# A value product on four 32-column tiles, and a key up-projection with the weights stationary

### What is the reference?

```python
# cross-attention: 16 heads of 32, 64 queries, 1024 keys for each of 2 batches
scores = jnp.einsum('bhnd,bhld->bhnl', q, k) * inv_sqrt_d + mask[:, None]
attn = jax.nn.softmax(scores, axis=-1)
o = jnp.einsum('bhnl,bhld->bhnd', attn, v)
return _w8a8_linear(o.transpose(0, 2, 1, 3).reshape(B, N, C), wo, bo)

# latent attention: 16 heads of 128, latent width 128
kv_c = x @ Wkd.T + bkd
k_cnt = (kv_c @ Wku.T + bku).reshape(b, s, H, DH)
v = (kv_c @ Wvu.T + bvu).reshape(b, s, H, DH)
```

### What was edited?

The value product gives each of the four heads a 32-column tile of its own, with only that head's 64 query columns streaming. Its output is 128 channels x 64 queries, so the copy, the transposes back and the division change shape: the division is one multiply over 64 partitions, with the inverted row sums of the two heads of a pair laid side by side. The key up-projection makes the weights the stationary operand and streams the 128 tokens, so that its output is already the transposed key; it writes `tps` directly, and ScalarE's copies and TensorE's transposes of the keys are gone.

```diff
-        ot = [tmp[:, P * i:P * (i + 1)] for i in range(2)]
+        ot = [tmp[:, P * i:P * i + S] for i in range(2)]
...
-                copy(ot[i % 2], pvp[:, P * (i % 4):P * (i % 4 + 1)]).then_inc(ot_r, 1)
+                copy(ot[i % 2], pvp[:, S * (i % 4):S * (i % 4 + 1)]).then_inc(ot_r, 1)
...
-            for j in range(4):
-                up_stage(j)
             value_evac(0)
...
-                c = slice(b * NPAIR + j0, b * NPAIR + j1)
-                r = slice(16 + b * NPAIR + j0, 16 + b * NPAIR + j1)
                 v.wait_ge(e_done, b * NPAIR + j1)
-                link(nc.vector.reciprocal(rsum[:, r], rsum[:, c]))
+                pairs = lg[0:S, b, :].rearrange("p (j two) -> p j two", two=2)
+                for t in range(2):
+                    nc.vector.reciprocal(pairs[:, j0:j1, t], rsum[S * t:S * (t + 1), b * NPAIR + j0:b * NPAIR + j1]).then_inc(rs_inv, 1)
+                v.wait_ge(rs_inv, 2 * (b + (j0 > 0) + 1))
                 v.wait_ge(ot_mm, b * 4 + j1 // 2)
-                pv4 = misc[:, :].rearrange("p (j two d) -> p j two d", j=NPAIR, two=2)
-                o4 = ob[:, :].rearrange("p (j two d) -> p j two d", j=NPAIR, two=2)
-                for t in range(2):
-                    rr = slice(S * t, S * (t + 1))
-                    nc.vector.tensor_tensor(o4[S * b:S * (b + 1), j0:j1, t, :], pv4[rr, j0:j1, t, :],
-                                            rsum[rr, r].unsqueeze(2).to_broadcast([S, j1 - j0, XD]),
-                                            ALU.mult).then_inc(o_done, 1)
+                c = slice(2 * XD * j0, 2 * XD * j1)
+                nc.vector.tensor_tensor(ob[S * b:S * (b + 1), c].rearrange("p (h d) -> p h d", d=XD),
+                                        misc[0:S, c].rearrange("p (h d) -> p h d", d=XD),
+                                        lg[0:S, b, 2 * j0:2 * j1].unsqueeze(2).to_broadcast([S, 2 * (j1 - j0), XD]),
+                                        ALU.mult).then_inc(o_done, 1)
...
                 for t in range(8):
-                    for h2 in range(2):
-                        last = nc.tensor.matmul(pvp[64 * h2:64 * (h2 + 1), P * g:P * (g + 1)],
-                                                vbuf[b][:, t, P * g + 64 * h2:P * g + 64 * (h2 + 1)],
-                                                ptbuf[h2][:, P * t:P * (t + 1)], start=t == 0, stop=t == 7)
+                    for h in range(4):
+                        d = slice(XD * h, XD * (h + 1))
+                        last = nc.tensor.matmul(pvp[d, S * g:S * (g + 1)], vbuf[b][:, t, P * g + XD * h:P * g + XD * (h + 1)],
+                                                ptbuf[h // 2][:, P * t + S * (h % 2):P * t + S * (h % 2 + 1)],
+                                                start=t == 0, stop=t == 7, tile_position=(0, XD * h))
...
-                nc.tensor.transpose(misc[:, P * (i % 4):P * (i % 4 + 1)], ot[i % 2], ident[:, :]).then_inc(ot_mm, 1)
+                nc.tensor.transpose(misc[0:S, P * (i % 4):P * (i % 4 + 1)], ot[i % 2], ident[:, :]).then_inc(ot_mm, 1)
...
+            def key_up(j):
+                if j >= 2:
+                    pe.wait_ge(up_out, j - 1)
+                for i in range(HG):
+                    d = slice(512 * j + P * i, 512 * j + P * (i + 1))
+                    last = mm3(tps[j % 2][:, P * i:P * (i + 1)], split(where[WKU_Q], lambda t: t[:, d]),
+                               split(cT, lambda t: t[:, 0, :]), True, True)
+                last.then_inc(up_t, 1)
+
             wait_item(WKU_Q)
             for j in range(4):
-                if j >= 2:
-                    pe.wait_ge(up_nat, j - 1)
-                last = mm3(up_ps[j % 2], split(cT, lambda t: t[:, 0, :]),
-                           split(where[WKU_Q], lambda t: t[:, 512 * j:512 * (j + 1)]), True, True)
-                last.then_inc(up_mm, 1)
-                if j:
-                    up_transposes(j - 1)
+                key_up(j)
```

More of the change, by code:

```diff
@@ L129, in build @@
         small = sb("small", [P, 64])
-        ot = [tmp[:, P * i:P * (i + 1)] for i in range(2)]
+        ot = [tmp[:, P * i:P * i + S] for i in range(2)]
         pick = [small[:, 40 + i:41 + i] for i in range(2)]
-        rsum = sb("rsum", [P, 32])
+        rsum = sb("rsum", [P, 16])
         nmax = sb("nmax", [P, 32])
@@ L194, in build @@
         proj_mm, k_out, v_out = sem("proj_mm"), sem("k_out"), sem("v_out")
-        ot_r, ot_mm = sem("o_transposed_out"), sem("o_back_mm")
+        rs_inv, ot_r, ot_mm = sem("row_sums_inverted"), sem("o_transposed_out"), sem("o_back_mm")
         k_lo, q_hi, w_scaled, pick_set = sem("k_low_out"), sem("q_high"), sem("w_scaled"), sem("pick_set")
@@ L259, in build @@
         freed = [(proj_mm, n) for n in (last_c[0], last_k, last_v, last_c[1], last_c[2], last_c[3])]
-        freed += [(down_mm, 1), (kr_mm, 1), (kr_mm, 2), (qr_mm, 1), (qr_mm, 2), (up_mm, 4), (vu_mm, 4)]
-        freed += [(up_mm, 5 + j) for j in range(4)] + [(wo_mm, j + 1) for j in range(4)]
+        freed += [(down_mm, 1), (kr_mm, 1), (kr_mm, 2), (qr_mm, 1), (qr_mm, 2), (up_t, 4), (vu_mm, 4)]
+        freed += [(up_mm, 1 + j) for j in range(4)] + [(wo_mm, j + 1) for j in range(4)]
         block = ctx.enter_context(nc.Block())
@@ L596, in up_stage @@
             def up_stage(n):
-                act.wait_ge(up_mm, n + 1)
-                if n >= 2:
+                act.wait_ge(up_mm, n - 3)
+                if n >= 6:
                     act.wait_ge(up_t, n - 1)
@@ L962, in _ @@
             cut = 2 * XD * (NPAIR - 2)
-            v.wait_ge(o_done, 4)
+            v.wait_ge(o_done, 2)
             link(nc.vector.tensor_reduce(small[:, 54:55], ob[:, 0:cut], AX.X, ALU.max, apply_absolute_value=True))
@@ L967, in _ @@
             attend_out(1, NPAIR - 2, NPAIR)
-            v.wait_ge(o_done, 6)
+            v.wait_ge(o_done, 3)
             link(nc.vector.tensor_reduce(small[:, 55:56], ob[:, cut:D], AX.X, ALU.max, apply_absolute_value=True))
@@ L1330, in back @@
                 if i == 4:
+                    pe.wait_ge(o_done, 1)
+                if i == 7:
                     pe.wait_ge(o_done, 2)
-                if i == 7:
-                    pe.wait_ge(o_done, 4)
-                nc.tensor.transpose(misc[:, P * (i % 4):P * (i % 4 + 1)], ot[i % 2], ident[:, :]).then_inc(ot_mm, 1)
+                nc.tensor.transpose(misc[0:S, P * (i % 4):P * (i % 4 + 1)], ot[i % 2], ident[:, :]).then_inc(ot_mm, 1)
             part(16)
@@ L1464, in up_transposes @@
             def up_transposes(n):
-                pe.wait_ge(up_nat, n + 1)
-                if n >= 2:
-                    pe.wait_ge(up_out, n - 1)
+                pe.wait_ge(up_nat, n - 3)
+                pe.wait_ge(up_out, n - 1)
                 for t in range(4):
@@ L1488, in _ @@
                 last.then_inc(vu_mm, 1)
-                if j == 0:
-                    up_transposes(3)
             def query_up(j):
@@ L1493, in query_up @@
                 wait_item(q)
-                pe.wait_ge(up_nat, j + 3)
+                if j >= 2:
+                    pe.wait_ge(up_nat, j - 1)
                 for k in range(QT):
```

### What does the profiler show before the change?

One profiled execution on the slowest core, in us unless ns is written; L12 is line 12 of the kernel. 1 busy time (PEld: TensorE's weight loads), 2 busy tenths in 40 slices (PEclk: granted clock), 3 DMA queues, 4 the chain that ended last, 5 costly groups with the idle time before them and its releaser, 6 DMA issues.

```text
span 343.2 us, 5177 instructions
## 1 busy us (share of the span) xinstructions
PE 324.2 (94%) x1988; PEld 273.5 (80%) x1988; DVE 257.9 (75%) x400; ACT 202.5 (59%) x287; POOL 27.6 (8%) x46
## 2 busy tenths in 40 slices
PE   8999999999999899979999798988899999999995
PEld 8878778778777677668876697778799999999993
DVE  2799834655353736746689989789999999999984
ACT  4636533134335427741467688466687987978871
POOL 1200000000011000542200200121000000000000
PEclk9999999999999999999999999999999999999999
DMA  6999301300004200231984579474589899899000
GB/s 198 411 373 286 125 2 31 125 0 1 2 0 124 92 2 0 94 125 40 343 303 157 169 275 386 182 258 172 218 317 395 326 390 370 323 392 365 24 2 31
DMA packets 17544, 63.71 MB, mean 186 GB/s; under 512 B 2128, under 2 KB 2256, under 8 KB 15600
## 3 DMA queue, kind: packets, MB, share of 16 engines
q1 hardware_dynamic: 16832, 61.02, 48.2%
q0 software_dynamic: 688, 2.36, 2.3%
HBM read 63.11 MB, written 0.26 MB: 185 GB/s over the span
## 4 chain that ended last, share of the span: by engine, by line
PE 70%; DVE 19%; ACT 5%; issue 3%; DMA 2%; POOL 0%; DVEq 0%; ACTq 0%; POOLq 0%
PE proj L1179 10%; PE proj L1181 9%; PE proj L1180 9%; PE pvp L1613 6%; DVE hl L738 5%; PE pvp L1323 4%; PE sps L1301 4%; PE tps L1311 3%; PE sps L1179 3%; PE sps L1181 3%; PE pvp L1617 3%; PE sps L1180 3%; ACT hl L442 2%; PE pvp L1237 2%; DMA raw<-in_wqu 2%
## 5 line engine op out<-in xcount | busy, mean ns | idle before, releaser
L442 ACT ACTIVATE hl<-raw 128x2048 fp32r<-128x2048 f32 (+3 forms) x39 | 55.8, 1431 | 22.3 <-PE proj L1181 11.5
L442 ACT ACTIVATE hl<-area 128x1408 fp32r<-128x1408 f32 (+2 forms) x39 | 52.3, 1370 | 4.7 <-PE tps L1181 4.7
L1179 PE MATMUL proj<-hl 128*128 128x512 f32 x128 | 52.2, 408 | 0.1
L1181 PE MATMUL proj<-hl 128*128 128x512 f32 x128 | 50.0, 391 | 0.0
L1180 PE MATMUL proj<-hl 128*128 128x512 f32 x128 | 49.9, 390 | 0.0
L1071 DVE TENSOR_TENSOR hl<-area,hl 128x1408 fp32r<-128x1408 f32 x26 | 42.0, 1614 | 1.1 <-ACT hl L442 1.1
L738 DVE TENSOR_TENSOR hl<-raw,hl 128x2048 fp32r<-128x2048 f32 (+1 forms) x17 | 35.6, 2094 | 3.2 <-ACT hl L442 3.2
L1179 PEld LDWEIGHTS proj<-hl 128*128 128x128 f32 x128 | 24.1, 188 | 6.7 <-DVE keys_b L820 1.2
L1181 PEld LDWEIGHTS proj<-hl 128*128 128x128 f32 x128 | 24.0, 188 | 5.3
L1180 PEld LDWEIGHTS proj<-hl 128*128 128x128 f32 x128 | 24.1, 188 | 4.4
L1179 PE MATMUL sps<-hl,yTh 128*128 128x352 f32 (+1 forms) x76 | 26.6, 350 | 1.0 <-DVE hl L1071 1.0
(11 more groups left out here) (266 smaller groups left out, 695.7 us busy)
## 6 DMA issues: line engine op xcount, KB each, us to landing
area<-in_w1r SPq DMA_DIRECT2D x12, 704.0 KB, 6.1
area<-in_w3r SPq DMA_DIRECT2D x12, 704.0 KB, 7.5
area<-in_w2r SPq DMA_DIRECT2D x7, 768.0 KB, 4.6
raw<-in_wom SPq DMA_DIRECT2D x4, 1024.0 KB, 4.8
raw<-in_ctx SPq DMA_DIRECT2D x3, 1024.0 KB, 13.0
raw<-in_wqu SPq DMA_DIRECT2D x4, 768.0 KB, 4.3
raw<-in_w2r SPq DMA_DIRECT2D x4, 768.0 KB, 5.0
raw<-in_w1r SPq DMA_DIRECT2D x4, 704.0 KB, 5.9
```

The costliest lines, as they stand in the source:

```text
L442: return nc.scalar.activation(o, i, ACT.Copy)
L1179: nc.tensor.matmul(o, w[0], m[0], start=start, stop=False)
L1181: return nc.tensor.matmul(o, w[0], m[1], start=False, stop=stop)
```

### What were the times without the change?

| what | value |
|---|---|
| median of 3 runs | 345.39 us (345.17 to 345.41) |
| the profiled execution's own time | 345.47 us |
| its span | 343.2 us |
| PE busy | 324.2 us (94%) |
| DVE busy | 257.9 us (75%) |
| ACT busy | 202.5 us (59%) |
| chain that ended last, by engine | PE 70%, DVE 19%, ACT 5% |
| line L1323 (value product) on that chain | 4% |
| line L738 (low halves, DVE) on that chain | 5% |
| granted TensorE clock | full in all 40 slices |

### What was predicted before the run?

The prediction took TensorE to bound the kernel where the change acts first. From 345.4 us it took 5.5 for the value products and 0.4 for the key up-projection, giving 339.5 us, with a range of 337.3 to 343.6.

### Did it help?

The kernel now needs 1.7% less time.

The changed kernel takes 339.38 us (median of four runs, 339.19 to 339.44) against 345.39 before (345.17 to 345.41): 6.0 us less, a ratio of 0.9826 with a 95% interval of 0.9809 to 0.9843. The span of its profiled execution is 337.1 us instead of 343.2, and TensorE's granted clock is full in all 40 slices of both pages, so the clock plays no part.

The account below looks back on a forecast made before the run.

Parts of the forecast that it names:

- Four tiles overlap as two do, and a group of four needs 55 to 75 ns: Value product in cross-attention: four tiles side by side, some 55 to 75 ns a group, 16 groups making 0.9 to 1.2 us.
- 0.75 us off each product: Cross-attention's eight value products, about 1.90 us each before: 0.75 us saved on each, 6 us in all.
- Most of it arrives, say 5.5 us of 6, since what follows is chained to it: After the value products: quantisation, splits and loads are chained to them, so 5.5 of the 6 us saved reach the end.
- The key up-projection wins about 0.5 us (0.4 in the sum), VectorE's two waits for key tiles; TensorE neither gains nor loses much: Key up-projection: only VectorE's 0.25 and 0.36 us waits can be won; TensorE's 48 short passes take 3 to 5 us.
- the 0.06 to 0.11 us that had been allowed: Key up-projection on TensorE: forecast cost of each of the 48 passes of 128 columns.
- VectorE carries the chain in that stage: Key up-projection: VectorE is on the chain, so its waits for key tiles, about 0.5 us, are all that can be won.
- The strongest way to the other side: Key stage's 48 passes take 10.6 us, rotation 4 us late; four value-product tiles win nothing; near 349 us; chance of slower 0.06.

### Why was the prediction right, and which terms were off?

The prediction was 339.5 us with a range of 337.3 to 343.6; the kernel takes 339.38. **The main cause is the value product: each pass streams 64 columns instead of 128, and the four heads, one on each 32-column tile of the array, run side by side, so that twice as many passes cost no more time and a product costs 1.03 us instead of 1.90.** With the value product changed alone the kernel took 340.0 us, 5.3 of the 6.0 us; with the same instructions ordered so that neighbours use the same tile a product cost 3.11 us, and the kernel 354.37. Four tiles that each stream all 128 columns were not tried.

Point by point:

- *Four tiles overlap as two do, and a group of four needs 55 to 75 ns.* Right, at the lower end: 55 ns. The term "0.75 us off each product" was a little small; it was 0.87, 7.0 us for eight. The Trainium skill, "TensorE: Matmul & The Clock Gate", section "Measured speedup vs the span model", gives three column tiles a speedup of 2.38 at 512 streamed columns; here four tiles at 64 columns gave 3.0 (3.11 over 1.03), which agrees in kind. One tile's passes are some 56 ns apart in either order.
- *Most of it arrives, say 5.5 us of 6, since what follows is chained to it.* The 5.5 us are what arrived at the end of the cross-attention, but out of 7.0. The loss was 1.5 us and not 0.5: two errors of size that cancelled by luck. The argument "what follows is chained to it" holds for the first four products, which have projection work of TensorE behind them and hand on 0.87 us each. It fails for the fifth, behind which only 0.22 us were won, and these by VectorE. There the last key part has to be copied out and split on ScalarE and VectorE, and VectorE then works without a pause (division, diagonal, score reductions, copies) until 0.10 us before the sixth product starts, in the kernel before too (5.22 us, now 5.00); the old product hid beside that chain already. Shortening TensorE's wait for the key part alone left the time at 339.43 us and the distance from the fifth product to the sixth at 5.93 us. Moving VectorE's diagonal (0.85 us) alone, to a place where it cost time elsewhere, brought the distance to 5.43; the shortened wait and the diagonal moved into idle time together brought it to 5.15, and the kernel to 338.80 us. The Trainium skill, "TensorEngine Tiling (Array Packing)", section "PSUM Bottleneck", warns that copies out of PSUM may bind once TensorE is faster. The trace agrees in part: TensorE waits 0.54 us for the last key part, which is copied out of PSUM, behind the shortened product. But these are copies of a neighbouring product and not of the tiled one, and taking that wait away alone won nothing.
- The sixth product handed on 0.60 us. Behind it TensorE waits for VectorE's reductions of the scores before, which end at 136.85 us, so that the next scores start 1.29 us after the product's start and not 1.03; before, these reductions ended while the product still ran (140.60 us, with the next scores at 141.26).
- The eighth product handed on 0.34 us. The last division used to wait for TensorE; in the changed kernel it follows VectorE's own work, and its distance from the product fell by 0.47 us and not by 0.87 (3.05 to 2.58). VectorE's steps behind it are 0.20 us shorter. But the row of scales that VectorE copies (it ends at 149.51 us) releases the dummy products that keep TensorE busy, and the transposes of the quantised rows, whose data are there at 151.83, stand behind these dummies until 152.34, a gap of 0.51 us; before, it was 0.18. What held back the sixth and the eighth product was read from the traces and not tried.
- *The key up-projection wins about 0.5 us (0.4 in the sum), VectorE's two waits for key tiles; TensorE neither gains nor loses much.* Right: the stage alone took 0.5 us off (344.83 against 345.3), and in the whole change the rotation behind the stage gained 0.57 us more than the stage's entry (6.11 against 5.54). Both waits, of 0.25 and 0.36 us, are gone and VectorE leaves the first key tiles with 0.79 us won (the split that follows them starts at 174.58 instead of 180.91, 6.33 us earlier, against the stage's 5.54). Of this 0.22 us are given back: the 48 short passes take 5.3 us (110 ns each), where 12 long passes (0.23 us each) and 16 transposes (0.11 us each) took 4.5, so that the last key tile is late. The price of a short pass lay at the upper end of the 0.06 to 0.11 us that had been allowed.
- *VectorE carries the chain in that stage.* Not quite, in the kernel before. VectorE was idle for only these two waits, but the profile's chain comes to it over a weight transfer and ScalarE (start us, us, what):

```profile
170.08 6.36 DMA raw<-in_wqu
...
176.46 1.49 ACT hl L442
177.95 0.49 ACT y L442
...
178.49 0.66 PE tps L1469 x4
...
180.30 0.69 DVE area L1010
```

  ScalarE's copy of the first key product, which TensorE had ended at 177.37 us, stood in ScalarE's program behind a weight split that had waited for that transfer. With ScalarE's copies gone this path is gone, and VectorE does carry the chain.
- *The strongest way to the other side*, a slower kernel near 349 us, needed short passes of 220 ns in the key stage and four tiles that overlap no better than two; they took 110 ns, and the tiles overlapped.

### What carries over to other kernels?

A product that throws part of its result away (here two heads' queries against two heads' channels) can be cut into more column tiles: the useful part alone streams, and here the tiles ran side by side when neighbours in program order sat on different tiles. The order of the loops decided: the same instructions were three times as slow with neighbours on the same tile (3.11 us for 1.03). To see how much of such a saving arrives, write down the starts of the repeated operation in the trace of before and ask of each what else ends there. Where another engine's chain sets the next start, the saving stops; and taking away the wait that shows is not enough when a second chain runs beside it.

### What did the runs show of the hardware?

- A pass that streams 128 fp32r columns took 110 ns, where 512 columns take 230 and 352 take 160 (160 ns is the distance of two starts in the expert products of the kernel before). At 128 columns the time is not in proportion to the columns any more. Whether the weight load of each pass or the short stream sets this was not tried.
- Four 32-column tiles of 64 fp32 columns each: 16 ns per pass on average, against 49 ns when neighbours share a tile. On one tile a pass starts some 56 ns after the one before in both orders, and on the two 64-column tiles of before, with 128 columns, every 110 ns. The Trainium skill, "TensorE: Matmul & The Clock Gate", section "Back-to-back issue gap", gives about 25 ns as the least distance for streams of up to 64 columns; with four tiles side by side the measured mean distance is shorter, so that figure is no floor across tiles here. On one tile the distance was 56 ns, and no run shows a shorter one.
